# A looped long convolution with 48 outputs a block in place of 64

## The edit

One constant. All else follows from it.

```diff
-OW = 64
+OW = 48
```

## The computation

```python
z  = u @ w_in + b_in                       # [tokens, 3*256]
z  = short_conv(z, sf_w, 3 taps) + sf_b
x0, x1, v = split(z, 3)
v  = v * x1
y[t, c] = sum(k[s, c] * v[t - s, c] for s in range(1024))   # the long convolution
out = ((y + v * filt_bias) * x0) @ w_out + b_out
```

## Baseline

| what | value |
| --- | --- |
| time, median of 3 runs | 1793.62 us (1793.23 to 1803.76) |
| profiled execution's own time | 1798.39 us |
| its span on the slowest core (3) | 1796.6 us |
| spans of the eight cores | 1778.9 to 1796.6 us |
| first to last matmul start of the long convolution | 1251.3 to 1369.4 us |
| busy in the span: TensorE, VectorE, ScalarE | 86%, 53%, 37% |

### One profiled run, no edit

One profiled execution on the slowest core, in us unless ns is written; L12 is line 12 of the kernel. 1 busy time (PEld: TensorE's weight loads), 2 busy tenths in 40 slices (PEclk: granted clock), 3 DMA queues, 4 the chain that ended last, 5 costly groups with the idle time before them and its releaser, 6 DMA issues. The chain is left out here.

```text
span 1796.6 us, 30337 instructions; the slowest of 8 cores (1778.9 to 1796.6 us)
## 1 busy us (share of the span) xinstructions
PE 1551.7 (86%) x12576; PEld 1008.6 (56%) x12576; DVE 954.2 (53%) x1837; ACT 670.3 (37%) x1212; POOL 39.7 (2%) x118
## 2 busy tenths in 40 slices
PE   6733999999999866999999999987896689788986
PEld 2610333333333243899988999845895345485556
DVE  5633888888883026943449343285111454455536
ACT  3610656565657703111102111156222344424433
POOL 0200000000000000000000000000000000000000
PEclk9855999999999958999999999999998898989879
DMA  5231001010100031211112111020794200200001
GB/s 176 95 114 65 19 25 39 25 40 24 41 6 7 7 96 30 73 51 59 48 29 65 59 59 48 19 73 5 197 232 115 94 1 1 83 17 1 1 6 56
DMA packets 75425, 98.75 MB, mean 55 GB/s; under 512 B 12348, under 2 KB 61852, under 8 KB 75063
## 3 DMA queue, kind: packets, MB, share of 16 engines
q1 hardware_dynamic: 71762, 95.16, 18.1%
q10 hardware_dynamic: 3558, 2.17, 0.4%
HBM read 85.94 MB, written 11.06 MB: 54 GB/s over the span
## 5 line engine op out<-in xcount | busy, mean ns | idle before, releaser
L934 DVE TENSOR_REDUCE a0s_mx<-PS 128x1 f32<-128x512 f32 (+2 forms) x608 | 342.3, 618 | 95.4 <-PE PS L982 89.9
L957 ACT ACTIVATE a0s_PT<-PS 128x1024 f32<-128x1024 f32 (+7 forms) x384 | 277.6, 762 | 227.9 <-PE PS L999 181.6
L982 PE MATMUL PS<-a0s_KS,a0s_QS 97*128 97x512 bf16 (+2 forms) x608 | 200.9, 374 | 0.6 <-DVE a0s_mx L934 0.4
L999 PE MATMUL PS<-a0s_QS,a0s_KS 100*128 100x512 bf16 (+3 forms) x640 | 172.6, 346 | 29.7 <-DMA a0s_QS<-a0s_mrow 28.0
L1015 PE MATMUL PS<-a0s_PT,a0s_VU 128*17 128x384 f32 (+3 forms) x1856 | 183.2, 416 | 0.0
L1256 PE MATMUL PS<-f_B,f_w_hi 128*128 128x448 f32 x384 | 143.7, 374 | 20.8 <-DVE f_B L514 14.3
L1297 ACT ACTIVATE f_tmp<-PS,f_sh 128x448 f32<-128x448 f32 x64 | 40.6, 634 | 279.3 <-PE PS L1258 279.3
L1257 PE MATMUL PS<-f_B,f_w_hi 128*128 128x448 f32 x384 | 142.5, 371 | 0.0
L1258 PE MATMUL PS<-f_B,f_w_lo 128*128 128x448 f32 x384 | 142.4, 371 | 0.0
L1598 PE MATMUL PS<-strip,lc_R 128*12 128x64 f32 x4608 | 106.5, 263 | 13.8 <-DMA strip<-kpad 7.3
L1256 PE MATMUL PS<-f_A,f_w_hi 128*128 128x448 f32 x320 | 117.8, 368 | 0.0
(11 more groups left out here) (256 smaller groups left out, 2336.3 us busy)
## 6 DMA issues: line engine op xcount, KB each, us to landing
strip<-kpad SPq DMA_DIRECT2D x32, 792.0 KB, 7.5
f_raw<-in_h SPq DMA_DIRECT2D x32, 512.0 KB, 3.5
qk_parts<-a0p_parts SPq DMA_DIRECT2D x24, 256.0 KB, 3.0
f_raw<-in_w SPq DMA_DIRECT2D x16, 256.0 KB, 2.7
a0s_QS<-qk_parts SPq DMA_DIRECT2D x16, 192.0 KB
a0s_KS<-qk_parts SPq DMA_DIRECT2D x16, 192.0 KB
a_wqkv<-in_wqkv SPq DMA_DIRECT2D x2, 1536.0 KB, 9.7
f_w<-in_l_w SPq DMA_DIRECT2D x2, 1364.0 KB
```

The source lines that it names most:

```text
L934: nc.vector.tensor_reduce(mx[h % 2][:, q, j:j + 1], ps[:, 0:w], AX_X, ALU.max).then_inc(p1_read, 1)
L957: nc.scalar.activation(PT[kt % NPT][:, 1024 * g + lo:1024 * (g + 1)], src[:, lo:1024], ACT.Exp).then_inc(exp_done, 1)
L982: nc.tensor.matmul(ps[:, 0:w], qs[0:STK, q * P:(q + 1) * P], ks[0:STK, j * T0:j * T0 + w], start=not diag, stop=True, skip_group_check=dia ...
L999: mm = nc.tensor.matmul(ps[:, lo - qc * T0:T0], KS[h % RING][:, kt * P:(kt + 1) * P], QS[h % RING][:, lo:(qc + 1) * T0], start=not diag, s ...
```

## Measured

New time over old: 0.9949, so faster.

The kernel with 48 outputs a block took 1793.9 us in the median of 22 runs, the kernel before 1802.9 us beside it. The ratio of their undisturbed runs is 0.9949, with a 95% interval of 0.9926 to 0.9971: about 9 us of 1,800 (4 to 13 us). The forecast was 4.5 us in the other direction. (Some runs of both kernels, in which the cores of one die had a lower clock, are left out of the ratio.)

A forecast was written before the change was run, and what follows sets the result against it. The prediction took preparation and convolution as bounding in series, with weight loads setting the convolution's pace. Windows +12.2, strip waits -5, shorter matmuls -3 and store packets +0.3 gave +4.5 us: 1798 us, range 1786 to 1811 us.

The forecast's parts named there:

- the loads set the pace, so that shorter matmuls bring little: Looped convolution: weight loads of at least 88 ns over four column groups give 22 ns a record; 48 columns save 3 us.
- strongest rival: Looped convolution: the 64 columns set the pace, records fall by a quarter of 22.2 ns, saving 25 us, about 1776 us.
- The waits for strips: Inside the convolution loop: strips fall from 792 to 600 bytes, so waits of about 5 us should go.
- The preparation, counted as +12.2 us: Preparation of the rows of R: 24 more windows at 0.51 us, in series with the projections, add 12.2 us.
- The waits of the loop's first pass that the profile puts down to issue: First pass of the convolution loop: 6 us of instruction waits were forecast to stay.
- The smaller store packets: Stores: smaller packets were forecast to add about 0.3 us.
- The opposite rival: Convolution weight loads: cost goes by stationary columns, 16 for 12, about 30 us more, 1830 us; no own chance given.

## Looking back

### Why the prediction was wrong

**The main cause of the outcome.** The moving operand's columns lie 12 bytes apart, and that strided read sets the pace of the loop: with the 64 values read side by side, in matmuls of the same shape, a group of 144 records took 2.15 us in place of 3.19 us. With 48 strided columns in place of 64 the group falls to 2.45 us, the strips, 24% shorter, come fast enough to let it, and the loop falls from 115.0 to 92.4 us. With 48 columns and short strips put into the kernel before, and its 72 windows kept, the time fell to 0.9887 of it, the loop to 93.7 us. The preparation, with 24 windows more, then takes 14.6 us back. That leaves the 9 us (ratio 0.9949).

**The step that failed: "the loads set the pace, so that shorter matmuls bring little", counted as 3 us.** It rested on a coincidence: the shortest weight load lasts 88 ns, and a quarter of that is the 22 ns of a record. After the change the shortest load lasts 92 ns and a record takes 17 ns, so the loads of the four column groups cannot set the pace in that way. What the runs showed in its place is a cost by column. With 64 strided columns a record takes 22.2 ns, with 48 17.0 ns, with 64 columns side by side 14.9 ns. The prediction had this case as its strongest rival, at a quarter of 22.2 ns a record and 25 us. The measured term is (22.2 - 17.0) ns x 4,608 = 24 us at most; the loop got 22.6 us shorter.

The same 22.2 ns could be read as 64 columns of 0.35 ns each, which gives 16.6 ns for 48. The trace before has one shape of this matmul only, but it held a sign against the loads. The first group of the loop on its core 0, by line 1598 and by window:

```profile
L1598 PEld LDWEIGHTS PS<-strip,lc_R x148: 94/136/138, 1246.5 to 1250.3; 128*12 128x12 f32 x148
L1598 PE MATMUL PS<-strip,lc_R x144: 277/307/308, 1246.5 to 1250.3; 128*12 128x64 f32 x144
...
1246.60:1250.30 3.70, 3.70 (x144) 3.70 (x148) 0.65 (x2) 0.00 (x0) 0.00 (x0) 0.50 0.03 7
```

At a granted clock of 0.50 (1.2 GHz) a load lasts 136 ns in the median, a quarter of which is 34 ns, and yet a record starts about every 26 ns. At the full clock the median load of 101 ns gives 25 ns, more than 22.2; only the shortest load fitted. On these rows the column reading had the better case.

**The waits for strips, counted as 5 us gained, did not go.** They were 4.6 to 7.4 us a core and are 5.8 to 6.9 us (with about 2 us ahead of the first matmul in each). The bytes fell by 24%, but so did the time of a group, and DMA stayed 0.96 to 0.97 busy. With short strips and the old matmuls the waits did fall to 2.2 us and the loop to 109.0 us, so the term was right for a loop that keeps its pace, and wrong once the loop changed it. The shorter strips still earned their part, in another place: with 48 columns and the full strips TensorE waited 18 to 22 us for them and the loop took 110.2 us. Neither part alone is worth more than 6 us, both together are worth 21 us, because TensorE's 3.19 us a group and the 3.4 us that the full strips took were nearly equal.

**The preparation, counted as +12.2 us, had the right mechanism and was 2.4 us short.** Twenty-four windows at 0.51 us lie in series with the projections; the stage grew by 14.6 us. The cores point to the clock for the rest. Two of them (5 and 6) came out at 84.9 and 85.0 us with a mean clock of 0.92 in the stage; before, the core with that mean clock (4) took 73.3 us, so that the windows themselves cost 11.7 us there. The other six took 88.1 to 89.2 us, at a mean clock of 0.80 to 0.83, for two different reasons. On cores 4 and 7 the granted clock falls in the stretch where TensorE only transposes and waits. On core 7 after the change:

```profile
1190.00:1227.00 37.00, 31.53 (x128) 19.48 (x127) 28.57 (x55) 27.22 (x52) 0.00 (x0) 1.00 0.00 0
1227.00:1240.00 13.00, 10.89 (x48) 7.49 (x47) 6.92 (x12) 11.91 (x23) 0.00 (x0) 0.69 0.00 1
1240.00:1262.00 22.00, 15.27 (x70) 11.43 (x68) 8.38 (x15) 12.83 (x23) 0.00 (x0) 0.66 0.00 0
```

A mean of 0.66 to 0.69 says that it spent much of the time at 1.2 GHz, and two pairs of windows then take 2.37 us in place of 2.0 us. The same happened in the kernel before (0.54 from 1227 to 1240 us on its core 7), but for fewer windows. The Trainium skill's "TensorE: Matmul & The Clock Gate", section "Part 1: The HAM clock gate (the "warmup" mystery)", has the engine at half clock by default and released by activity; by that rule, the trace agrees in that the clock fell where TensorE had short bursts of transposes with waits between them.

On cores 0 to 3 the clock stood at 0.81 for 49 to 57 us of the stage (and at 0.50 for 10 to 18 us), a level that the profile of the kernel before never shows. Core 1 after the change, and core 7 of the run with nothing but 48 moving columns:

```profile
1200.00:1240.00 40.00, 33.53 (x137) 20.97 (x135) 22.75 (x41) 31.71 (x60) 0.00 (x0) 0.81 0.00 1
...
1193.00:1200.00 7.00, 5.72 (x22) 3.43 (x21) 6.37 (x13) 5.54 (x11) 0.00 (x0) 0.81 0.01 2
```

So that level came without the extra windows too: in that second run, cores 6 and 7 had 15 us of it and their preparation took 75.6 and 77.2 us, the other six 72.3 to 74.2 us. So a part of the 14.6 us is the clock that the profiled run happened to get, and not the change; cores 4 to 7, which had none of that level, grew by 13.8 us in the median. This split was read from the traces and not tried by a run of its own.

**The waits of the loop's first pass that the profile puts down to issue stayed**, as forecast: 6.2 us on core 3 before, 5.2 us on core 7 after. **The smaller store packets**, counted as +0.3 us, cannot be seen: the end of the block took 19.9 us for 20.4, within its spread.

**The opposite rival**, a load whose cost goes by stationary columns, fell: with 12 and with 16 stationary columns and 48 moving ones a group takes about 2.45 us.

**The sum.** Forecast +12.2 - 5 - 3 + 0.3 = +4.5 us. Measured by stage, +14.6 - 22.6 - 0.4 = -8.4 us. The sign turned on one term, the cost of a moving column. That the 1798 us of the forecast lies within 5 us of the measured 1793.9 us is luck: it was counted from 1793.6 us, the median of three runs of the kernel before, which over 22 runs came to 1802.9 us.

### What to carry to other kernels

Where TensorE and the DMA queue stand at the same time per step (here 3.19 us and about 3.4 us, with DMA 0.97 to 1.00 busy), price a change only with both moved: either one alone gives almost nothing, and a wait that the change should take away comes back when the step gets shorter. Look at the byte step of a moving operand before taking its matmuls for load-bound or issue-bound; a layout that puts its columns side by side may be worth more than a smaller shape, where the granted clock is high. And count what a smaller block costs upstream: the windows that feed it grew by a third, and they lay in series.

### What the runs showed of the hardware

**A strided moving operand is slower, and its pace is the same at a granted clock of 0.81 and of 1.00.** For float32, four groups of output partitions, 64 columns, clock 1.00: 22.2 ns a record with the columns 12 bytes apart, 14.9 ns with 4 bytes. No other step was measured. In the changed kernel, the four cores of one die had a granted clock of 0.81 of 2.4 GHz in the steady loop (1300 to 1340 us), the four of the other die 1.00. The windows of core 1 and then those of core 4, and the copies that mark two groups of core 1:

```profile
1290.00:1310.00 20.00, 19.54 (x1132) 18.75 (x1126) 4.48 (x8) 7.39 (x32) 0.00 (x0) 0.81 0.98 223
...
1290.00:1310.00 20.00, 19.09 (x1101) 18.21 (x1093) 4.49 (x8) 7.15 (x32) 0.00 (x0) 1.00 0.93 220
```

```profile
1290.47 0.56 DVE L1580 COPY lc_R<-R 128x768 f32<-128x768 f32 x1 [2.31 <-PE PS L1598]
1292.91 0.56 DVE L1580 COPY lc_R<-R 128x768 f32<-128x768 f32 x1 [1.88 <-PE PS L1598]
1295.35 0.56 DVE L1580 COPY lc_R<-R 128x768 f32<-128x768 f32 x1 [1.88 <-PE PS L1598]
```

A group takes 2.44 us there, as it does at a clock of 1.00, and the loops of that die took 91.7 to 92.6 us, those of the other 91.2 to 93.5 us.

**At 1.2 GHz the pace does follow the clock, and the stride costs nothing.** The first group of the loop ran at a granted clock of 0.50 on several cores. With 64 strided columns (kernel before, core 0, rows above) a record started about every 26 ns. The first group with 64 columns side by side on core 0, and with 48 strided columns in the kernel before on core 0:

```profile
L1600 PE MATMUL PS<-strip,lc_R x140: 276/314/314, 1255.4 to 1259.0; 128*12 128x64 f32 x140
1255.50:1259.10 3.60, 3.60 (x140) 3.60 (x144) 0.63 (x2) 0.00 (x0) 0.00 (x0) 0.50 0.03 7
...
L1598 PE MATMUL PS<-strip,lc_R x136: 248/277/277, 1250.1 to 1252.8; 128*12 128x48 f32 x136
```

That is 26 ns side by side as well, and about 20 ns for 48 strided columns, in place of 14.9 and 17.0 ns at the full clock. These times fit two limits, of which the slower counts: one that moves with the clock, and one of the strided read that stays the same from 0.81 to 1.00. What part of the chip holds the second is not shown.

The level of 0.81 was not expected: it is neither full nor half. The Trainium skill's "TensorE: Matmul & The Clock Gate", section "Seeing it yourself", has a whole die held at 13/16 (0.81) once three of its cores run dense matmuls. By that rule the trace agrees on the first die only: the other die ran the same loop at 1.00.

The Trainium skill's "SBUF — State Buffer", section "Door 1: The DMA port swizzle", says in its note on cachelines that SBUF reads at full bandwidth only with at least two accesses in a 16-byte line. By that, float32 columns 12 bytes apart often find only one value in a line, and the runs at the full clock agree in direction: 22.2 against 14.9 ns. The same note lets float32 stride by 4 elements for free; here a step of 3 already costs that much, and the measurement decides.

**Column groups overlap, but not fully.** A record of 64 columns lasts 258 ns in the trace while a new one starts every 22.2 ns, so the length of a record says nothing of the pace; it has to be read from the ends of whole groups.
